# Edge counts on GpSimd, and adjacency sections of 204 to 270 columns, in a four-layer graph network

### Which function is being tuned?

```
h   = relu(layernorm(x))
cnt = segment_sum(ones, dst);  mean(v) = segment_sum(v[src], dst) / max(cnt, 1)
g   = relu(batchnorm(mean(h) @ W1l + b1 + h @ W1r))        # 256 wide
x   = x + mean(g) @ W2l + b2 + g @ W2r
# then three more layers, each x = x + layer(relu(layernorm(x))):
#   filters from 50 edge attributes (softplus MLP) times gathered rows, segment_sum
#   two relational rounds: segment_sum((h @ W[r])[rel, src], dst)
#   segment_sum(edge_weight * (h @ K)[src], dst), then selu
```

### What does the change do?

The count plane is left out of the sections, and its matmuls and one-hots out of the first build. GpSimd counts instead: for each of the 192 groups four compares, one add of two chunks each, and two adds into the second plane of `agg`, which then holds one count per partition. The hidden stage sums them over the partitions by a matmul with ones, and takes maximum and reciprocal at full width; the per-node inverses of the second aggregation are cut out at the beginning of its round. Each section has its own width, 204 to 270 columns, instead of 272. The four left groups are summed after section 0 instead of after section 12, and GpSimd begins to count behind them. The branch with `TALL_WIN` is never taken: no window is over 19.

```diff
-SEC_COLS = 272
+SEC_COLS = (268, 252, 270, 247, 238, 267, 240, 261, 221, 230, 243, 252, 204)
+TALL_WIN = 20
+FIRST_BUILT = 1
...
     # build_tensor, for each unit of two chunks
-                            nc.tensor.matmul(bank[:, 0:N_TILES * w], part_wide[g % 2][:, :, j], pair_wide[g % 2][:, 0:N_TILES * w, j],
-                                             start=(j % UNIT_CHUNKS == 0), stop=(j % UNIT_CHUNKS == UNIT_CHUNKS - 1))
-                        for j in range(u * UNIT_CHUNKS, (u + 1) * UNIT_CHUNKS):
-                            last = nc.tensor.matmul(bank[:, N_TILES * w:PLANES * w], ones_b[:, :], dst_hot[:, g % 2, 0:w, j],
+                            last = nc.tensor.matmul(ADJ[unit % 4][:, 0:N_TILES * w], part_wide[g % 2][:, :, j], pairs,
                                                     start=(j % UNIT_CHUNKS == 0), stop=(j % UNIT_CHUNKS == UNIT_CHUNKS - 1))
...
     # build_vector
-                hot(dst_hot[:, b, 0:w, :], dst_16, w)
                 hot(part_wide[b], part_16, P)
...
+        def build_counts(pool):
+            for g in range(A_GROUPS):
+                w = window_of(g)
+                if g % 2 == 0:
+                    pool.load(unit_bases, unit_base_i[0:1, g * UNITS:(g + 2) * UNITS])
+                if g:
+                    pool.wait_ge(chain_g.sem, chain_g.at(2 * g))
+                for u in range(UNITS):
+                    for j in range(UNIT_CHUNKS):
+                        edge = g * GROUP + u * UNIT_CHUNKS + j
+                        last = nc.gpsimd.tensor_scalar(dst_hot[:, u, j, 0:w], iota_f[:, 0:w], dst_32[:, edge:edge + 1], None, ALU.is_equal)
+                last.then_inc(chain_g.sem, 1)
+                pool.wait_ge(chain_g.sem, chain_g.at(2 * g + 1))
+                if g:
+                    pool.wait_ge(counted.sem, g * UNITS)
+                nc.gpsimd.tensor_tensor(dst_sum[:, :, 0:w], dst_hot[:, :, 0, 0:w], dst_hot[:, :, 1, 0:w], ALU.add).then_inc(chain_g.sem, 1)
+                pool.wait_ge(chain_g.sem, chain_g.at(2 * g + 2))
+                for u in range(UNITS):
+                    unit = g * UNITS + u
+                    column = pool.snap(unit_bases[unit % 4], min_val=0, max_val=NODES)
+                    if u:
+                        pool.wait_ge(counted.sem, unit)
+                    into = agg[:, 1, bass.ds(column, w)]
+                    nc.gpsimd.tensor_tensor(into, into, dst_sum[:, u, 0:w], ALU.add).then_inc(counted.sem, 1)
...
     # sage_hidden, for each of 7 blocks of 512 nodes; the five linked steps and the product with PSUM go
+                        dve.wait_ge(z_made.sem, z_made.at(q + 1))
+                        nc.vector.tensor_scalar(agg[:, 1, cols], ps[6 + q % 2][:, 0:n * P], 1.0, None, ALU.max).then_inc(capped_z.sem, 1)
+                        dve.wait_ge(capped_z.sem, capped_z.at(q + 1))
+                        link(nc.vector.reciprocal(agg[:, 1, cols], agg[:, 1, cols]), chain_v, dve)
+                        nc.vector.tensor_tensor(m_cols[:, cols], agg[:, 0, cols], agg[:, 1, cols], ALU.mult).then_inc(m_ready.sem, 1)
...
     # edge_round
+                    if counts:
+                        pool.wait_ge(gathers_summed.sem, 1)
+                        build_counts(pool)
...
-                        build_tensor(pe)
+                        build_tensor(pe, range(FIRST_BUILT))
     # ... the turn of the left groups, then
+                    if counts:
+                        build_tensor(pe, range(FIRST_BUILT, SECTIONS))
```

More of the change, by code:

```diff
@@ L39 @@
 SECTIONS = 13
-SEC_COLS = 272
+SEC_COLS = (268, 252, 270, 247, 238, 267, 240, 261, 221, 230, 243, 252, 204)
+MOST_COLS = max(SEC_COLS)
 A_WIN = 19
@@ L47 @@
 A_UNITS = A_GROUPS * UNITS
-PLANES = N_TILES + 1
+TALL_WIN = 20
+FIRST_BUILT = 1
 SPLIT = 13
@@ L63 @@
 assert all(n % 2 == 0 and w <= A_WIN for _, _, n, w in SEGMENTS) and sum(n for _, _, n, _ in SEGMENTS) == A_GROUPS
-assert PLANES * A_WIN <= BANK and SEC_COLS <= BANK and A_WIN <= WIN
+assert N_TILES * A_WIN <= BANK and MOST_COLS <= BANK and A_WIN <= WIN
 class Tally:
@@ L95, in build_gnn @@
         rel_table = scratch("rel_table", (NODES * N_REL, D))
-        sec_dram = scratch("sec_dram", (SECTIONS, P, N_TILES * SEC_COLS))
+        sec_dram = scratch("sec_dram", (SECTIONS, P, N_TILES * MOST_COLS))
         min_dram = scratch("min_dram", (2, N_GROUPS * UNITS))
@@ L117, in build_gnn @@
         further_rel = sb("further_rel", [P, GROUP])
-        adj_mem = sb("adj_mem", [P, 2 * PLANES * SEC_COLS])
-        adj = [adj_mem[:, b * PLANES * SEC_COLS:(b + 1) * PLANES * SEC_COLS].rearrange("p (t d) -> p t d", d=SEC_COLS) for b in range(2)]
+        adj_mem = sb("adj_mem", [P, 2, N_TILES * MOST_COLS])
+        adj = [adj_mem[:, k % 2, 0:N_TILES * cols].rearrange("p (t d) -> p t d", d=cols) for k, cols in enumerate(SEC_COLS)]
+        adj_flat = adj_mem[:, :, :].rearrange("p b c -> p (b c)")
         a_pair = sb("a_pair", [P, A_GROUPS * GROUP])
@@ L124, in build_gnn @@
         unit_col_i = sb("unit_col_i", [1, A_UNITS], i32)
-        sec_col_i = sb("sec_col_i", [1, A_UNITS], i32)
+        unit_base_i = sb("unit_base_i", [1, A_UNITS], i32)
+        sec_col = sb("sec_col", [1, SECTIONS])
+        sec_col_i = sb("sec_col_i", [1, SECTIONS], i32)
         iota_pair = sb("iota_pair", [P, N_TILES * A_WIN], fp16)
-        ones_b = sb("ones_b", [P, P], bf16)
-        dst_hot = sb("dst_hot", [P, 2, A_WIN, GROUP], bf16)
+        ident_b = sb("ident_b", [P, P], bf16)
+        dst_hot = sb("dst_hot", [P, UNITS, UNIT_CHUNKS, A_WIN])
+        dst_sum = sb("dst_sum", [P, UNITS, A_WIN])
         pair_16 = h_cols[:, 1, 0:A_GROUPS * 2].bitcast(fp16)
         part_16 = h_cols[:, 1, 400:400 + A_GROUPS * 2].bitcast(fp16)
-        dst_16 = h_cols[:, 1, 800:800 + A_GROUPS * 2].bitcast(fp16)
-        iota_wide = h_cols[:, 1, 1200:1200 + 2 * N_TILES * A_WIN].bitcast(fp16).rearrange("p (c j) -> p c j", j=GROUP)
+        dst_32 = h_cols[:, 1, 800:800 + A_GROUPS * GROUP]
+        iota_wide = h_cols[:, 1, 1600:1600 + 2 * N_TILES * A_WIN].bitcast(fp16).rearrange("p (c j) -> p c j", j=GROUP)
         pair_size = GROUP * N_TILES * A_WIN // 2
@@ L148, in build_gnn @@
         hot_more = sb("hot_more", [P, GROUP, WIN])
-        attr = adj_mem[0:N_GAUSS, 0:SLOTS * G_EDGES].rearrange("p (s e) -> p s e", s=SLOTS)
-        soft = adj_mem[:, SLOTS * G_EDGES:(SLOTS + 2) * G_EDGES].rearrange("p (s e) -> p s e", s=2)
-        filt = adj_mem[:, (SLOTS + 2) * G_EDGES:(2 * SLOTS + 2) * G_EDGES].rearrange("p (s e) -> p s e", s=SLOTS)
+        attr = adj_flat[0:N_GAUSS, 0:SLOTS * G_EDGES].rearrange("p (s e) -> p s e", s=SLOTS)
+        soft = adj_flat[:, SLOTS * G_EDGES:(SLOTS + 2) * G_EDGES].rearrange("p (s e) -> p s e", s=2)
+        filt = adj_flat[:, (SLOTS + 2) * G_EDGES:(2 * SLOTS + 2) * G_EDGES].rearrange("p (s e) -> p s e", s=SLOTS)
         ident = sb("ident", [P, P])
@@ L255, in build_gnn @@
         adj_added = tally("adj_added")
-        counts_added = tally("counts_added")
+        counted = tally("counted")
+        gathers_summed = tally("gathers_summed")
         product_made = tally("product_made")
@@ L335, in _ @@
                                                  base=3, pattern=[[0, P]], channel_multiplier=-1), chain_g, pool)
-                    nc.gpsimd.memset(ones_b[:, :], 1.0)
                     nc.gpsimd.iota(iota_i, pattern=[[1, N_TILES * A_WIN]], base=0, channel_multiplier=0).then_inc(wanted.sem, 1)
-                    for _, g, n, w in SEGMENTS:
+                    for k, g, n, w in SEGMENTS:
                         nc.gpsimd.memset(win_row[:, g * UNITS:(g + n) * UNITS], float(w))
-                        last = nc.gpsimd.memset(last_row[:, g * UNITS:(g + n) * UNITS], float(SEC_COLS - w))
+                        last = nc.gpsimd.memset(last_row[:, g * UNITS:(g + n) * UNITS], float(SEC_COLS[k] - w))
                     last.then_inc(rows_made.sem, 1)
-                    nc.gpsimd.memset(adj_mem[:, :], 0.0)
+                    nc.gpsimd.memset(adj_flat, 0.0)
                 @block.scalar
@@ L346, in _ @@
                     act.wait_ge(wanted.sem, 1)
-                    nc.scalar.copy(iota_wide, iota_i.rearrange("p (c o) -> p c o", o=1).broadcast_to([P, N_TILES * A_WIN, GROUP]))
+                    nc.scalar.copy(iota_wide, iota_i[:, 0:N_TILES * A_WIN].rearrange("p (c o) -> p c o", o=1)
+                                   .broadcast_to([P, N_TILES * A_WIN, GROUP]))
                     act.wait_ge(stage_out[0].sem, 32)
@@ L351, in _ @@
                         last = nc.scalar.copy(sec_row[:, at], half_row[:, g * UNITS:g * UNITS + 1].broadcast_to([P, n * UNITS]))
+                    last.then_inc(taken_s.sem, 1)
+                    for k, (g, n) in enumerate(SEC_GROUPS):
+                        last = nc.scalar.copy(sec_col[:, k:k + 1], half_row[0:1, g * UNITS:g * UNITS + 1])
                     last.then_inc(taken_s.sem, 1)
@@ L373, in _ @@
                     nc.vector.tensor_copy(iota_pair[:, :], iota_i)
```

(129 more changed lines are left out.)

31 lines of the change are left out of this document (6 added, 25 removed).

### Where does the old version spend its time?

How to read it: one execution, slowest core, us unless ns; L and a number is a source line. 1 busy time by engine, 2 the same in 40 slices (tenths; PEclk the granted TensorE clock), 3 DMA queues, 4 the chain that set the end, 5 groups by cost and what they waited for, 6 DMA issues and landing times. The chain is left out here.

```text
span 4150.0 us, 59303 instructions
## 1 busy us (share of the span) xinstructions
PE 2924.0 (70%) x14241; PEld 2181.4 (53%) x14241; DVE 2029.3 (49%) x6532; ACT 1239.1 (30%) x3060; POOL 2332.8 (56%) x2448
## 2 busy tenths in 40 slices
PE   2799989888888888876555556556655655555598
PEld 1455558666666666654444555444443434333376
DVE  7888742366666666663333333343343444444412
ACT  1012220222222222243333333433343444444310
POOL 3000000177777777735777777775577777777610
PEclk9999989878787778786555555566766666667698
DMA  3122207322222222223222222223322233322165
GB/s 84 68 102 102 101 24 276 131 74 72 74 72 72 74 72 72 74 91 102 53 52 53 52 86 52 86 52 122 113 86 85 56 93 93 100 86 85 45 225 187
DMA packets 130355, 373.59 MB, mean 90 GB/s; under 512 B 45057, under 2 KB 65384, under 8 KB 121794
## 3 DMA queue, kind: packets, MB, share of 16 engines
q0 software_dynamic: 76800, 157.44, 14.8%
q1 hardware_dynamic: 53442, 214.80, 14.1%
HBM read 261.10 MB, written 110.97 MB: 90 GB/s over the span
## 5 line engine op out<-in xcount | busy, mean ns | idle before, releaser
L1134 POOL DMA_INDIRECT rows<-rel_table,cur_idx x1568 | 1499.9, 957 | 604.0 <-issue 455.9
L1190 PE MATMUL ps<-onehot,rows 128*128 128x64 f32 x4800 | 927.4, 359 | 893.2 <-DMA rows<-rel_table,cur_idx 741.8
L1190 PEld LDWEIGHTS ps<-onehot,rows 128*128 128x128 f32 x4800 | 853.0, 267 | 1062.6 <-issue 769.4
L1296 ACT ACTIVATE h_cols<-m_cols,agg 128x128 bf16<-128x128 bf16 x2304 | 691.6, 387 | 1166.3 <-DVE m_cols L1411 1166.3
L1134 POOL DMA_INDIRECT rows<-table,cur_idx x832 | 793.7, 954 | 344.3 <-issue 235.3
L1379 DVE TENSOR_TENSOR agg<-agg,ps 128x64 f32 (+1 forms) x600 | 133.7, 223 | 920.7 <-PE ps L1190 905.1
L1222 PE MATMUL ps<-m_cols,h_cols 128*128 128x100 bf16 (+10 forms) x2304 | 473.6, 382 | 117.9 <-ACT h_cols L1296 117.8
L954 PE MATMUL ps<-adj_mem,h_rows 128*128 128x272 f32 x1950 | 492.1, 407 | 0.9 <-DVE adj_mem L1024 0.9
L1222 PEld LDWEIGHTS ps<-m_cols,h_cols 128*128 128x128 bf16 x2304 | 263.1, 130 | 281.2 <-issue 160.8
L954 PEld LDWEIGHTS ps<-adj_mem,h_rows 128*128 128x128 f32 x1950 | 371.5, 195 | 72.5 <-DVE adj_mem L1024 1.0
L1184 PE MATMUL ps<-sq_w,adj_mem 128*128 128x128 f32 x1584 | 407.0, 396 | 0.0
(11 more groups left out here) (197 smaller groups left out, 2536.3 us busy)
## 6 DMA issues: line engine op xcount, KB each, us to landing
sec_dram<-adj_mem SPq DMA_DIRECT2D x22, 3400.0 KB, 11.0
adj_mem<-sec_dram SPq DMA_DIRECT2D x22, 1768.0 KB, 6.9
adj_mem<-sec_dram SPq DMA_DIRECT2D x22, 1632.0 KB, 6.9
rows<-rel_table,cur_idx POOLq DMA_INDIRECT x1568
adj_mem<-in_attr_cols SPq DMA_DIRECT2D x204, 100.0 KB
rows<-table,cur_idx POOLq DMA_INDIRECT x832
rel_table<-h_cols SPq DMA_DIRECT2D x25, 512.0 KB, 2.6
rel_table<-m_cols SPq DMA_DIRECT2D x25, 512.0 KB, 2.6
```

The lines of the kernel that those rows point to most:

```text
L1134: nc.gpsimd.indirect_dma_start(rows[:, s, j, :], None, source, bass.IndirectOffsetOnAxis(ap=cur_idx[:, s, j:j + 1], axis=0)).then_inc(gath ...
L1190: last = nc.tensor.matmul(into[:, 0:WIN], rows[:, s, j, :], hot[:, j, :], start=(j == 0), stop=(j == GROUP - 1))
L1296: last = nc.scalar.activation(weight_hot[m][:, p, j, :], part_hot[m][:, j, :], ACT.Copy, scale=a_weight[:, p, edge])
```

### How long did it take before?

| | |
|---|---|
| profiled execution | 4151.72 us, span 4150.0 us |
| busy, share of the span | PE 70%, DVE 49%, ACT 30%, POOL 56% |
| granted TensorE clock, mean | 0.742 |
| section products, L954 | 1950 records, 492.1 us busy, mean 407 ns |
| pair matmuls of the first build, L982 | 768, 239.1 us busy, mean 430 ns |
| adds of the banks, L1024 | 384, 178.6 us busy, mean 465 ns |

### What happened to the run time?

The kernel now needs 3.3% more time.

The changed kernel takes 4286.85 us (median of four runs, 4283.78 to 4292.58) against 4151.35 us before: the ratio is 1.0328, with a 95% interval of 1.0310 to 1.0346. It is 135 us slower.

What follows compares the result with a forecast made beforehand. TensorE bounds the late build, then VectorE would; TensorE bounds the reload rounds. Gains of 56 (build), 28 (reloads) and 5 make 89 us; about 35 lost to waits and overrun leaves some 55: 4096 us, between 4045 and 4195.

Steps and rivals of the forecast that it cites:

- the price of counting on GpSimd: First build: seven narrower, partly dependent GpSimd instructions take 1.1 to 1.6 us a group, within about 1.7 us available each.
- the way to the other side: Build: dependent GpSimd steps and VectorE contention make a group 2.6 us; counting ends 170 us past the build, kernel about 4230.
- The contention: Build: GpSimd and VectorE's one-hots hold each other up; waits and an overrun beyond the build lose about 35 us.
- 14 us for each reload round: Two reload rounds: TensorE is busy without a gap, mean width falls from 272 to 245.6; 28 us in both.
- 56 for the build: First build: 35 us off the last 58 groups, 11 off the 38 before them, 10 off the first 96.
- some 5 for its last product and the hidden stage together: End of the build and hidden stage: the last product and the stage give some 5 us more.
- the step behind that sum: Late build: without counts TensorE gives back about 0.9 us a group, VectorE becomes the limit, about 0.6 us is gained.

### Why was the prediction wrong?

I forecast 4096 us, faster, and the kernel took 4287 us. The step that failed is the price of counting on GpSimd: 1.1 to 1.6 us for each group of 512 edges, with 35 us lost to waits and an overrun. The mechanism, by which the end of the build waits for the counting if that takes too long, was named as the way to the other side, with 2.6 us a group and 4230 us; it is what happened, at 2.9 (557 us for 192 groups).

**The main cause: GpSimd's counting ends 203 us after the build.** With the counting left out and all else kept, the changed kernel took 4076 us, 68 us less than before on the same chip; with it the hidden stage waits from 511.8 to 714.9 us, while TensorE, VectorE and ScalarE have nothing to do.

**A group's own price was mis-sized: forecast 1.1 to 1.6 us, measured 2.4 us.** I went by one row of a GpSimd instruction with an input, a select of 128 columns in 283 ns, and took it that instructions of 4 to 19 columns would be cheaper. They are not. A compare takes 0.3 us at any of these widths, an add on whose end the next step waits 0.40 to 0.44 us from start to start, and a group is four compares and three adds. Seven times the 283 ns of that row would have been 2.0 us before any wait. By itself this makes 464 us of counting (the time it took with VectorE's one-hots left out) where some 354 us of build were left after section 0: 110 us too many. With the four compares made one subtract over the same elements, counting ended at 525.6 us and the kernel took 4096 us; that this is the figure I forecast is chance. The trace comes near to it for the elements, and shows what comes on top: with VectorE's one-hots left out, the add of the chunks took 204 ns over 8 columns and 260 over 38, which is 1.9 ns a column, so that of the 0.22 us of an add over 19 columns the elements are the small part, and from start to start it is 0.40.

**The contention was under-sized: forecast, with the overrun, at 35 us, measured about 90 by itself.** Beside the build GpSimd made 105 groups from 157.8 to 500.5 us, 3.26 us each, and behind it 82 from 510.0 to 712.5 us, 2.47 each. The timeline of the changed kernel shows one such wait:

```profile
493.70 0.24 POOL L1071 TENSOR_TENSOR dst_sum<-dst_hot 128x24 f32<-128x24 f32 x1
493.80 1.48 DVE L1014 TENSOR_TENSOR m_cols<-h_cols 128x512 bf16<-128x512 f16 x2
494.13 1.23 POOL L1079 TENSOR_TENSOR agg<-agg,dst_sum 128x12 f32 x1 [0.19 <-POOL dst_sum L1071]
...
495.54 0.21 POOL L1079 TENSOR_TENSOR agg<-agg,dst_sum 128x12 f32 x1 [0.18 <-POOL agg L1079]
```

The first add begins under VectorE's one-hots (two operands in SBUF) and ends 0.08 us after them, having taken 1.23 us; the next, after them, takes 0.21. With VectorE's one-hots left out, no such add took over 0.232 us, and 192 groups took 464 us instead of 555. These 91 us and the 110 above make up nearly all of the 203 us of waiting. The Trainium skill (SBUF — State Buffer, section "Who interferes with whom") states that a VectorE instruction with two SBUF inputs contends with a GpSimd instruction that reads SBUF, and that one with at most one such input, outside the two-port modes, doesn't; both agree with the trace, since VectorE's adds, with one operand in PSUM, still ran when the waits were gone. In the other direction the cost was small: without the counting the build ended less than 5 us earlier.

**The gain was about right where it came from TensorE's products.** Forecast were 14 us for each reload round; between the first and the last start of their products they gained 13.8 and 13.9. The first of them, before and after:

```profile
L954 PE MATMUL ps<-adj_mem,h_rows x650: 392/392/395, 627.7 to 776.4; 128*128 128x272 f32 x163
...
L963 PE MATMUL ps<-adj_mem,h_rows x650: 336/371/393, 795.2 to 930.1; 128*128 128x252 f32 x24, 128*128 128x204 f32 x13, 128*128 128x268 f32 x13, 128*128 128x270 f32 x13
```

The widths alone, in the kernel before, brought 40 us, 14 of them in the build. Taking the counts off TensorE and VectorE as well moved the beginning of the hidden stage from 557.7 to 507.8 us, when GpSimd doesn't count: 50 us, where I had 56 for the build, and some 5 for its last product and the hidden stage together.

**In the build the step behind that sum was off.** I had VectorE become the limit and 0.6 us off each of the last 58 groups, 35 us. With GpSimd not counting these groups took 178.5 us instead of 205.2 (from one product's add to another's), which is 0.46 us each, and the widths alone, in the kernel before, gave 0.16. TensorE stayed the busier engine there: between 360 and 480 us it was busy 37.8 to 38.6 of each 40 us, and VectorE 33.6 to 34.3. That 50 came near to 56 is therefore in part luck.

**The hidden stage was taken for a small gain, and lost 7 us.** It no longer makes a diagonal of inverses, but takes the reciprocal at full width: 3.35 us for 512 columns, where a multiply of the same shape takes 0.69. The trace of the kernel before has that instruction over four columns only (0.18 us), and the forecast worked out no price for it. That the reciprocal is the cause is read from these rows; no run put the old division back. The wait ahead of the stage had little part in it. TensorE's granted clock stood at 0.50 while it was idle and still at the start of the stage (716 to 720 us), the lower of its two levels (1.2 of 2.4 GHz), and the first four matmul records of the stage took 3.75 us, where they took 1.96 without the counting; but up to the first add of the residual the stage took 66.2 us without the wait and 67.1 with it, against 59.6 before.

So 68 us of gain were there, where I had summed 89, and 203 us of waiting came on top.

### What carries over to other kernels?

Work moved to an idle engine is free only up to the time that the others leave it: price it on that engine by the number of instructions and dependent steps, at the measured cost of a narrow instruction of the same kind, and not by elements. The kind matters: a compare of 4 columns took 0.295 us here, a clearing of 12 columns on the same engine 0.11. Before moving it, set that sum beside the window it has to fit in, and ask which instructions of a neighbour lengthen it: here 464 us stood against 354, and VectorE's one-hots added 91. If the work must move, make one instruction of several: the same elements in four instead of seven a group took 367 us instead of 555. That run subtracted; that a single instruction can also count is not shown.

### What did the runs show of the hardware?

- GpSimd's compares cost nearly the same from 4 to 19 columns: 295 ns on average at 4 and 334 ns at 19, with VectorE's one-hots out of the way; a subtract over 76 columns took 0.31 us.
- GpSimd and VectorE share the cost unevenly: VectorE's one-hots stretched a GpSimd add of 0.21 us to as much as 1.23 us, while the whole counting cost the build less than 5 us.
- VectorE's reciprocal of 512 f32 columns takes 3.35 us, 4.8 times as long as a multiply with two inputs of that shape (0.69 us).
